# Adjacency by 25 destination groups, transfers of 125 partitions in two parts, and rows by a table

## The diff under test

The adjacency is built in 25 groups of 25 destinations. Each group takes at most 5 chunks in a first round (a chunk is chosen by its rank among those that touch the group); a loop handles further rounds where a group has more. Two one-hots per group and five products of 125 columns each give the transposed adjacency at once, so the transposes go. ScalarE takes over the normalised nodes. Weights for W2, the shared experts and the ring no longer wait for the adjacency. Transfers that spanned 125 partitions are split into 112 and 13 (the zero fill goes to 128), in the tail on two queues. The rows of an expert's gather, transpose and scatter follow a table from 96 to 52 by position; the products keep their widths.

```diff
-    U = 11
+    EVEN = P // 16 * 16
+    PARTS = ((0, EVEN), (EVEN, P))
+    G = 25
+    NG = N // G
+    GB = P // G
+    U = 5
+    NV = NG * U
+    NSM = 8
...
+    ROW_STEPS = [(0, CAP), (12, 80), (NBIG, BIG), (32, 60), (44, 56), (54, 52)]
+    ROWS = [[r for a, r in ROW_STEPS if a <= j][-1] for j in range(E)]
...
-            sp.dma_start(x_sb[:], x_in.rearrange("(t p) d -> p t d", p=P)).then_inc(s_x, 16)
+            for a, b in PARTS:
+                sp.dma_start(x_sb[a:b, :, :], x_in.rearrange("(t p) d -> p t d", p=P)[a:b, :, :]).then_inc(s_x, 16)
...
-            sp.wait_ge(s_adj, T)
...
-                        sp.dma_start(x_tab[t * P:(t + 1) * P, :], xn[:, t, :]).then_inc(s_xtab, 16)
+                        for a, b in PARTS:
+                            sp.dma_start(x_tab[t * P + a:t * P + b, :], xn[a:b, t, :]).then_inc(s_xtab, 16)
...
+            a, b = PARTS[0]
             for t in range(T):
-                sp.dma_start(sums[1][:, t, :], out_tab[1][t * P:(t + 1) * P, :]).then_inc(s_sum1[t], 16)
+                sp.dma_start(sums[1][a:b, t, :], out_tab[1][t * P + a:t * P + b, :]).then_inc(s_sum1[t], 16)
             for t in range(T):
                 sp.wait_ge(s_fin, t + 1)
-                sp.dma_start(out[t * P:(t + 1) * P, :], x_sb[:, t, :]).then_inc(s_out, 16)
+                sp.dma_start(out[t * P + a:t * P + b, :], x_sb[a:b, t, :]).then_inc(s_out, 16)
...
-                g.dma_start(tab[0:N, :].rearrange("(t p) d -> p t d", p=P),
-                            zrows[:].unsqueeze(1).broadcast_to([P, T, D])).then_inc(s_pre, 16)
+                g.dma_start(tab[0:T * 128, :].rearrange("(t p) d -> p t d", p=128),
+                            zrows[:].unsqueeze(1).broadcast_to([128, T, D])).then_inc(s_pre, 16)
...
-                g.indirect_dma_start(out=xg[j % NX][0:CAPS[j], :], out_offset=None, in_=x_tab,
+                g.indirect_dma_start(out=xg[j % NX][0:ROWS[j], :], out_offset=None, in_=x_tab,
...
+            def at_copy(b, into, q):
+                out_t = aT[into].rearrange("p t (g d) -> p g t d", g=GB)
+                sc.activation(out_t[:, 0:4, :, :], ps[0:P, q, 0:4 * P].rearrange("p (g t d) -> p g t d", g=4, t=T),
+                              ACT.Copy).then_inc(s_atc, 1)
+                sc.activation(out_t[:, 4, :, :], ps[0:P, q + 1, 0:P].rearrange("p (t d) -> p t d", t=T),
+                              ACT.Copy).then_inc(s_atc, 1)
...
+            def group_onehots(g, slot):
+                c = slice(g * U, (g + 1) * U)
+                for one, iota, col in ((one_s, iota_s, col_s), (one_m, iota_m, col_m)):
+                    last = v.tensor_tensor(one[slot][:], iota[:].unsqueeze(1).broadcast_to([P, U, P]),
+                                           col[:, c].unsqueeze(2).broadcast_to([P, U, P]), ALU.is_equal)
+                last.then_inc(s_sm, 1)
...
+            block_onehots(0)
...
+            layernorm(None, x_sb, 1, None)
...
             dve.wait_ge(s_pre, PRE)
             v.memset(hT[:, :, N:NP], 0.0).then_inc(s_hpad, 1)
...
+            for b in range(1, T):
+                block_onehots(b, 0, 2)
+                at_diag(b - 1)
+                block_onehots(b, 2, GB)
             at_diag(T - 1)
...
+            def visit(g, slot, q):
+                at = ps[0:P, q + g % GB // 4, g % GB % 4 * P:(g % GB % 4 + 1) * P]
+                for u in range(U):
+                    last = t_.matmul(at, one_s[slot][:, u, :], one_m[slot][:, u, :], start=(u == 0), stop=(u == U - 1))
+                last.then_inc(s_vis, 1)
...
+            visits(0)
+            visits(1)
...
+            for b in range(2, T):
+                block_aggregate(b - 2)
+                visits(b)
+            block_aggregate(T - 2)
+            block_aggregate(T - 1)
```

More of the change, by code:

```diff
@@ L111, in gnn_moe_kernel @@
         pidx = m("pidx", [128, 1], f32)
[L112 to L115, removed]
         cmin = m("cmin", [C, 1], f32)
         cmax = m("cmax", [C, 1], f32)
[L118 to L127, removed]
+        grp_lo = m("grp_lo", [C, NG], f32)
+        grp_hi = m("grp_hi", [C, NG], f32)
+        touchf = m("touchf", [C, NG], f32)
+        touch = m("touch", [C, NG], bf16)
+        rank = m("rank", [C, NG], f32)
+        iota_u = m("iota_u", [C, U], f32)
+        grp_of = m("grp_of", [P, NV], f32)
+        iota_s = m("iota_s", [P, P], i16)
+        iota_m = m("iota_m", [P, P], i16)
+        steps = m("steps", [1, XROUNDS], f32)
+        more = m("more", [1, XROUNDS], f32)
+        most = m("most", [1, 2], f32)
+        rounds_i = m("rounds_i", [1, 1], i32)
+        negm = m("negm", [P, T], f32)
         st6 = m("st6", [128, T, 6], f32)
@@ L174, in gnn_moe_kernel @@
         srcf = rHT.place("srcf", [C, P], f32)
-        zrows = rHT.place("zrows", [P, D], f32)
+        zrows = rHT.place("zrows", [128, D], f32)
         dst_i = rHT.place("dst_i", [C, P], i32)
@@ L184, in gnn_moe_kernel @@
         w1 = [rRaw.place(f"w1_{i}", [128, KD, 512], f32) for i in range(2)]
-        win = rWin.place("win", [P, CP, P], bf16)
+        one_s = [rWin.place(f"one_s{i}", [P, U, P], bf16) for i in range(NSM)]
+        one_m = [rWin.place(f"one_m{i}", [P, U, P], bf16) for i in range(NSM)]
         rWin.rewind()
@@ L207, in gnn_moe_kernel @@
         ring += w1 + w2 + [ring_x]
+        src_s = rRt.place("src_s", [C, P], f32)
+        src_t = rRt.place("src_t", [C, P], f32)
+        code_m = rRt.place("code_m", [C, P], f32)
+        sel = rRt.place("sel", [C, NG, U], f32)
+        col_s = rRt.place("col_s", [P, NV], f32)
+        col_m = rRt.place("col_m", [P, NV], f32)
+        assert rRt.at - rRt.start <= 5120
+        rRt.rewind()
         onehot = [rOh.place("onehot0", [P, T, 2, 128], bf16), rRt.place("onehot1", [P, T, 2, 128], bf16)]
@@ L242, in gnn_moe_kernel @@
         s_a = sem("scalar_step")
[L243 to L247, removed]
+        s_edgef, s_touch, s_rank, s_code, s_sel, s_col, s_round = (sem(n) for n in (
+            "edges_float", "groups_touched", "chunk_ranks", "edge_codes", "chunk_choice", "chosen_columns", "rounds"))
+        s_vecT, s_sm, s_vis, s_atc, s_at, s_h0, s_nrm, s_xs = (sem(n) for n in (
+            "vectors_T", "group_onehots", "group_visited", "aT_copied", "aT_ready", "h0_ready", "norm_ready", "extra_round"))
         s_agg, s_hT, s_hpad = (sem(n) for n in ("aggregated", "hT_ready", "hT_padded"))
@@ L374, in _ @@
             g = nc.gpsimd
[L375 to L379, removed]
-            imp = dict(allow_small_or_imprecise_dtypes=True)
[L381 to L389, removed]
-                g.dma_start(tab[0:N, :].rearrange("(t p) d -> p t d", p=P),
-                            zrows[:].unsqueeze(1).broadcast_to([P, T, D])).then_inc(s_pre, 16)
-                g.dma_start(tab[DUMMY:TAB, :], zrows[0:CAP, :]).then_inc(s_pre, 16)
+            imp = dict(allow_small_or_imprecise_dtypes=True)
+            g.iota(grp_lo[:], pattern=[[G, NG]], base=0, channel_multiplier=0, **imp).then_inc(s_cst, 1)
+            g.iota(grp_hi[:], pattern=[[G, NG]], base=G, channel_multiplier=0, **imp).then_inc(s_cst, 1)
             g.memset(before[:], 1.0).then_inc(s_cst, 1)
-            pool.wait_ge(s_cst, 9)
+            pool.wait_ge(s_cst, 3)
             g.affine_select(out=before[:], in_=before[:], compare_op=ALU.is_gt, fill=0.0, base=0,
@@ L398, in _ @@
             g.memset(ones_b[:], 1.0).then_inc(s_cst, 1)
+            g.iota(iota_u[:], pattern=[[1, U]], base=-int(FAR), channel_multiplier=0, **imp).then_inc(s_cst, 1)
+            g.iota(grp_of[:], pattern=[[G, NG], [0, U]], base=0, channel_multiplier=0, **imp).then_inc(s_cst, 1)
+            g.iota(iota_s[:], pattern=[[1, P]], base=-P, channel_multiplier=0).then_inc(s_cst, 1)
+            g.iota(iota_m[:], pattern=[[1000, T], [1, G]], base=1000, channel_multiplier=0).then_inc(s_cst, 1)
+            g.iota(steps[:], pattern=[[U, XROUNDS]], base=U, channel_multiplier=0, **imp).then_inc(s_cst, 1)
+            g.memset(ident[:], 0.0).then_inc(s_cst, 1)
+            pool.wait_ge(s_cst, 11)
+            g.affine_select(out=ident[:], in_=ident[:], compare_op=ALU.not_equal, fill=1.0, base=0,
+                            pattern=[[-1, 128]], channel_multiplier=1).then_inc(s_cst, 1)
+            g.iota(pidx[:], pattern=[[0, 1]], base=0, channel_multiplier=1, **imp).then_inc(s_cst, 1)
+            g.memset(zrows[:], 0.0).then_inc(s_cst, 1)
+            pool.wait_ge(s_cst, 14)
+            g.dma_start(x_tab[DUMMY:TAB, :], zrows[0:CAP, :]).then_inc(s_pre, 16)
+            for tab in out_tab:
+                g.dma_start(tab[0:T * 128, :].rearrange("(t p) d -> p t d", p=128),
+                            zrows[:].unsqueeze(1).broadcast_to([128, T, D])).then_inc(s_pre, 16)
+                g.dma_start(tab[T * 128:TAB, :], zrows[0:TAB - T * 128, :]).then_inc(s_pre, 16)
             g.memset(ones_f[:], 1.0).then_inc(s_cst, 1)
@@ L487, in agg_copy @@
                 sc.activation(hT[:, :, b * P:(b + 1) * P],
[L488 to L501, removed]
```

(254 more changed lines are left out.)

132 lines of the change are left out of this document (33 added, 99 removed).

## What the kernel has to compute

```python
x = x + gnn(layernorm(x))                  # x: 625 x 512, 10,625 edges sorted by dst
#   agg = segment_sum(h[src], dst, 625); h = (1 + eps) * h + agg
#   h = relu(batch_norm(h @ W1 + b1))      # 512 -> 1024
#   h = relu(batch_norm(h @ W2 + b2))      # 1024 -> 512;  the layer returns its input + h
x = x + ffn(layernorm(x))
#   ffn = its input + 2 shared SwiGLU experts
#         + the top 6 of 64 SwiGLU experts, weighted (each expert: three 512 x 512 matrices)
```

## The kernel as it stood

| what | value |
|---|---|
| time, median of 3 runs | 833.97 us (833.4 to 834.65) |
| profiled execution: its own time, and its span | 833.87 us, 832.1 us |
| TensorE / VectorE / ScalarE / GpSimd busy, share of span | 91% / 34% / 24% / 21% |
| 45 to 70 us: TensorE, VectorE busy | 22.24, 19.81 of 25 us |
| 220 to 500 us: TensorE busy, DMA | 280.00 of 280 us, 351 GB/s |
| 500 to 780 us: TensorE busy, DMA | 280.00 of 280 us, 383 GB/s |
| 800 to 833 us: TensorE, VectorE busy, DMA | 0.00, 6.47 us, 120 GB/s |
| longest piece of the chain that ended last | 12.96 us from 808.86 us, DMA into sum |

### One profiled run, no edit

The page is one execution under the profiler, slowest core; times in us unless marked ns, Lnnn a source line. Parts: engine busy times, 40 slices in busy tenths (PEclk is TensorE's granted clock), DMA queues, the critical chain, the costliest instruction groups (busy, mean ns, idle before and its releaser), DMA issues. The chain is left out here.

```text
span 832.1 us, 18524 instructions
## 1 busy us (share of the span) xinstructions
PE 758.2 (91%) x7234; PEld 498.7 (60%) x7234; DVE 287.0 (34%) x904; ACT 197.1 (24%) x502; POOL 174.2 (21%) x154
## 2 busy tenths in 40 slices
PE   0799999998899999999999999999999999999920
PEld 0467777756566666666666665555666666565510
DVE  7776035268733344322221222222212222221003
ACT  0021124123133333333322222212222222222200
POOL 5000000001122333222231322323213223232210
PEclk9999999999999999999999999999999999999975
DMA  7300592123399999999999999999999999999933
GB/s 223 103 1 1 209 412 79 60 102 122 122 307 341 362 366 366 364 350 358 376 376 335 383 371 390 379 374 389 369 388 392 372 389 390 376 387 374 378 99 120
DMA packets 60395, 242.45 MB, mean 291 GB/s; under 512 B 7065, under 2 KB 7229, under 8 KB 43416
## 3 DMA queue, kind: packets, MB, share of 16 engines
q1 hardware_dynamic: 47790, 215.16, 67.6%
q0 software_dynamic: 11488, 22.83, 11.6%
q10 hardware_dynamic: 1034, 3.30, 1.0%
HBM read 225.72 MB, written 15.54 MB: 290 GB/s over the span
## 5 line engine op out<-in xcount | busy, mean ns | idle before, releaser
L418 POOL DMA_INDIRECT xg<-x_tab,idx_sb x64 | 71.5, 1116 | 585.0 <-DVE idx_sb L919 259.4
L1363 PE MATMUL ps<-ring,xT 128*64 128x256 f32 x1296 | 157.7, 386 | 0.6 <-ACT xT L585 0.6
L1363 PEld LDWEIGHTS ps<-ring,xT 128*64 128x64 f32 x1296 | 88.6, 137 | 44.7 <-issue 4.7
L429 POOL DMA_INDIRECT out_tab<-ysb,idx_sb x64 | 92.0, 1438 | 40.3 <-issue 21.3
L917 DVE TENSOR_REDUCE gates<-ps 128x1 f32<-128x3 f32 (+1 forms) x62 | 10.0, 162 | 255.5 <-PE ps L1270 254.8
L605 ACT ACTIVATE ysb<-ps 64x256 f32<-64x256 f32 x64 | 24.2, 378 | 304.2 <-PE ps L1363 179.2
L1363 PE MATMUL ps<-ring,hTj 128*64 128x256 f32 x624 | 75.4, 384 | 0.0
L1363 PE MATMUL ps<-w,xT 128*64 128x256 f32 x608 | 73.4, 383 | 0.0
L885 DVE TENSOR_TENSOR onehot<-iotaAB,slotv 125x640 bf16<-125x640 f32 (+1 forms) x64 | 67.2, 1051 | 1.1 <-PE ps L1278 1.0
L1363 PEld LDWEIGHTS ps<-ring,hTj 128*64 128x64 f32 x624 | 42.3, 137 | 29.8 <-issue 11.3
L975 DVE SCALAR_TENSOR_TENSOR hs<-hs,gates,ps 128x256 f32<-128x256 f32 x64 | 30.8, 481 | 72.0 <-PE ps L1363 38.1
(11 more groups left out here) (254 smaller groups left out, 880.3 us busy)
## 6 DMA issues: line engine op xcount, KB each, us to landing
ring<-in_L_ffn_Wg SPq DMA_DIRECT2D x41, 1024.0 KB
ring<-in_L_ffn_Wu SPq DMA_DIRECT2D x40, 1024.0 KB
ring<-in_L_ffn_Wd SPq DMA_DIRECT2D x39, 1024.0 KB
w<-in_L_ffn_Wd SPq DMA_DIRECT2D x20, 1024.0 KB
w<-in_L_ffn_Wg SPq DMA_DIRECT2D x19, 1024.0 KB
w<-in_L_ffn_Wu SPq DMA_DIRECT2D x19, 1024.0 KB
ring_x<-in_L_ffn_Wu SPq DMA_DIRECT2D x5, 1024.0 KB
ring_x<-in_L_ffn_Wd SPq DMA_DIRECT2D x5, 1024.0 KB
```

What stands on the lines that cost most here:

```text
L418: g.indirect_dma_start(out=xg[j % NX][0:CAPS[j], :], out_offset=None, in_=x_tab, in_offset=bass.IndirectOffsetOnAxis(ap=idx_sb[0:CAPS[j], ...
L429: g.indirect_dma_start(out=out_tab[h], out_offset=bass.IndirectOffsetOnAxis(ap=idx_sb[0:CAPS[j], j:j + 1].bitcast(u32), axis=0), in_=ysb[h ...
L1363: last = t_.matmul(ps[h * BIG:(h + 1) * BIG, bank, 0:AW], big(k), w[:, k, h * AW:(h + 1) * AW], start=(k == 0), stop=(k == KD - 1))
```

## A guess before measuring

The prediction took building the adjacency to bound the start, TensorE the stretch from 220 to 780 us, and transfers the end. 834 less 41 (adjacency), 14 (tail) and 2 (rows) gave 777 us, range 764 to 793.

## Measured

Run time went down by 6.9%.

The changed kernel takes 777.65 us (775.19 to 778.0, 4 runs), the kernel before, beside it, 834.31 us (833.4 to 836.36, 4 runs): a ratio of 0.9311, 95% interval 0.9286 to 0.9337. The profiled executions have spans of 832.1 and 775.8 us, 56.3 us apart.

A forecast was written before the change was run, and what follows sets the result against it.

The forecast's parts named there:

- The new adjacency is bound by VectorE's fifty one-hots of 0.72 us, 36 us.: Front: fifty VectorE one-hots take 36 us from about 8.5 us; VectorE ends near 56 us, W1 starts near 67 us.
- 9 us were put down for layer norm and small steps between the one-hots: Front, on VectorE: layer norm and small steps between the one-hots take 9 us, beside 2 us for the diagonals.
- All 41 us were put down to the work of the adjacency: Front: replacing the old adjacency's products, transposes and loops with one-hots starts W1 41 us earlier.
- A transfer of 125 partitions moves at a quarter of the weights' rate, and 112 spread as the weights do: 14 us in the tail.: Tail: reads and stores move 1.28 MB in 15 us each; with 112 partitions spread like weights, about 14 us less.
- Each direction was to take 5 to 6 us: Tail: the second sum's reads and the stores each take 5 to 6 us instead of 15 us.
- The earlier weights let the gain reach the end.: Weight stream: w2, shared weights and eight ring tiles load without waiting, so the front's 41 us should reach the end.
- Shorter transposes at 42 positions give 2 us.: Experts: shorter transposes at 42 positions save an estimated 2 us.
- The way to a slower kernel, overflow into extra tiles of about 25 us,: Behind the experts: smaller tables overflow, each extra tile costs 25 us, three end near 852 us; chance of slower 0.03.

## Review

### Why the time came out as predicted, and where the steps were off

The forecast was 777 us, from 764 to 793; 777.65 us were measured. **The main cause is the shorter front: the product with W1 starts at 66.65 us instead of 107.88 us, 41.2 of the 56.3 us by which the profiled executions differ.** The new adjacency, with the earlier weights, makes most of that: with every transfer put back to one piece of 125 partitions W1 still starts at 76.28 us, 31.6 us earlier than before, and the kernel took 802.46 us. The rest of the front, 9.6 us, needs the split transfers, which in the kernel before bring only 2.4 us. The tail, transfers alone, gives 13.9 us more.

- **The new adjacency is bound by VectorE's fifty one-hots of 0.72 us, 36 us.** Right, in size too. The prediction had VectorE end near 56 us and W1 start near 67 us. With a third one-hot per group, 18 us of work, W1 started 14.9 us later and the kernel took 792.27 us; the 2.5 us for which VectorE had waited for the zero fill absorbed most of the rest. In the changed kernel TensorE waits 14.1 us for one-hots. One term came out by luck: 9 us were put down for layer norm and small steps between the one-hots, which took 6.1 us (16.31 to 22.41 us), and the 2.46 us of waiting for the fill, which the prediction didn't have, filled most of that gap.

- **All 41 us were put down to the work of the adjacency, and the transfers were counted in the tail alone.** This step failed, though the sum didn't show it. VectorE waits for x before the layer norm and, as the program is ordered, for the finished zero fill of the output tables before its second block of one-hots, and only with the transfers split do both come nearly in time. With every transfer in one piece it waited 8.3 us for x and 4.6 us for the fill. With the zero fill alone back at 125 partitions VectorE waited 16.4 us for it instead of 2.5, W1 started 12.9 us later and the kernel took 790.47 us. The other way round, the transfers split in the kernel before brought W1 only 2.4 us forward (105.46 us): the fill came 8.7 us earlier there, but ScalarE, which had waited for it, then waited 7.0 us for TensorE's products. So the two parts gain more together (56.7 us, 834.31 to 777.65) than one by one (31.5 and 16.3 us, from 833.99 us).

- **A transfer of 125 partitions moves at a quarter of the weights' rate, and 112 spread as the weights do: 14 us in the tail.** Right in the total: from the last matmul to the end it took 35.8 us before and 21.9 us after, 13.9 us less, and with the transfers split in the kernel before 21.7 us. The DMA share in the tail rose from 0.31, as 5 of 16 engines make, to 0.68, and the rate from 120 to 214 GB/s. The Trainium skill, page "DMA: Bandwidth & Descriptors", section "Why a DMA increments its semaphore by 16 and not by 1", has a transfer use the largest number of engines up to 16 that divides the size of the slowest dimension (of those above 1) on both of its sides; worked out, that is 5 for 125 and 16 for 112. The share before agrees with it; the 0.68 after is more than ten engines can make (10/16 = 0.63), but doesn't show all 16. Spread as the weights do it did not: the rate stayed below their 383 GB/s. Each direction was to take 5 to 6 us, but the second sum took 7.3 us from the first issue to the last addition and the stores 7.9 us; as the two overlap by 3.3 us, the stretch took 11.8 us, within the 10 to 12 us of the forecast. The tail also got a second queue, for the 13 partitions left over, and no run parts that from the split. For the zero fill, on one queue in both kernels, going from 128 partitions to 125 was enough to move the end of VectorE's wait for it from 24.87 to 38.80 us.

- **The earlier weights let the gain reach the end.** Half right. The gain reached the end unshortened: W1 comes 41.2 us earlier and the last matmul 42.4 us. But it did not need the earlier weights for its reach: with them held until the adjacency was done, no product waited for weights, and the kernel took 780.65 us, 3 us more. These 3 us have another origin. With weights arriving at about 400 GB/s TensorE stood 4.11 us, put down to issue, ahead of W1 instead of 1.79 us (its input had been there for about 3.5 us), and then ran a stretch of ten us at a granted clock of 0.84 instead of 1.00, part of it at 1.2 instead of 2.4 GHz, so W1's product took 1.7 us longer. A branch on the number of rounds stands at that place in the program. The Trainium skill, page "Runtime: NRT & Kernel Launch", section "Instruction fetch mechanics", says that a taken branch to a page not yet loaded must wait until that page is fetched by DMA. That this is the wait was not tried and stays open; the traces show only that it is longer in the kernel whose transfers are busy there.

- **Shorter transposes at 42 positions give 2 us.** This term was over-sized, as far as the transposes show it: their total fell by 1.1 us (30.6 to 29.5), for transposes of 52 to 80 rows all take 232 to 235 ns, so that only the ten positions cut from 96 to 80 rows count. The times don't resolve even 2 us: with the table taken out the kernel took 776.65 us, 0.9328 (0.9305 to 0.935) of the kernel before, against 0.9311 (0.9286 to 0.9337) with it.

- **The way to a slower kernel, overflow into extra tiles of about 25 us,** did not come about: no extra tile ran. Its price was not tried.

### What to carry to other kernels

When a stage is shortened, ask what its first steps now wait for that they did not wait for before: here the zero fill was harmless in the old adjacency (8.7 us earlier gave at most 2.4 us), and in one piece of 125 partitions it cost 12.9 us in the new one. Ask too whether the work behind such a wait needs it: the one-hots don't use the fill. Read the DMA share of a stretch that is transfers alone; 0.31 says that most engines are idle, and here a split into 112 and 13 partitions on two queues brought such a stretch from 26.3 to 11.8 us. Before counting a saving from smaller shapes, look up two sizes of the same instruction: if 64 and 52 rows cost the same, nothing is saved.

### What was not expected of the hardware

- Prefetching weights had a gain of about 3 us though nothing was waiting for them: with the stream moved onto the end of the adjacency, TensorE's idle time by issue grew from 1.79 to 4.11 us and the granted clock behind it fell to 0.84 for ten us.
- The zero fill in one piece of 125 partitions landed later with x split (38.80 us) than with x in one piece too (35.46 us). That the weights behind x were then sooner under way beside it is a likely reason, not a tested one.
- A transpose's duration hardly depends on its rows at this size: 232 ns at 52 rows, 235 ns at 64, 232 ns at 80, 247 to 252 ns at 96.
